# The 8-head attention layer of a graph kernel as a 4-stage pipeline, with destination rows from block loads and a one-hot product

## The chip, the cores and the metric

The kernel runs on one core of one Trainium2 chip. The metric is device time in microseconds (us); lower is better. Names of engines: PE is TensorE (matmuls), DVE VectorE, ACT ScalarE, POOL GpSimd, SP SyncE (a queue of transfers).

## The reference

A graph of 3125 nodes with 256 features and 53,125 edges, sorted by destination. Seven layers over the edges: one attention layer with 8 heads and an edge encoder (layer 0), three mean layers, one normalised sum, two attention layers with 4 heads. The change is in layer 0:

```
h = (x @ W.T).reshape(n, 8, 32)
h_src, h_dst = h[src], h[dst]
alpha = sum(h_src * a_src) + sum(h_dst * a_dst)          # per edge and head
enc = relu(edge_attr @ edge_W.T + edge_b).reshape(-1, 8, 32)
alpha = alpha + sum(enc * h_dst, axis=-1)
alpha = where(alpha >= 0, alpha, 0.2 * alpha)
ex = exp(alpha - segment_max(alpha, dst)[dst])
denom = segment_sum(ex, dst)
out = segment_sum(h_src * (ex / denom[dst])[..., None], dst)
```

## The kernel before

Edges are cut into tiles of 128, eight tiles make a group, and a layer is a loop over 52 groups (416 tiles). Each layer first has its table (one row per node: h, and for attention the source and destination scores) in DRAM; the stages between layers (node_pe, node_act, node_dve) build the next table. Semaphores order the engines, and each engine runs its own instructions in the order written.

Layer 0, per group: GpSimd gathers eight tiles of destination rows by node index (drows, L1367; one buffer of two halves) and eight tiles of source rows (rows, L1377; two buffers). TensorE multiplies edge attributes by the encoder's weights in f32 (encode, L470). VectorE's score_half takes relu times destination rows (L919), reduces over 32 columns a head (L924), adds the scores; step adds the source's score (L954, L956). Then the maximum over each run of equal destinations: TensorE turns the scores (L482), VectorE scans both ways (L964, L965), runs that cross a tile are carried over on one partition (L972 to L980, PE L486 and L492), the maxima are subtracted (L983 to L990), TensorE turns back (L495), ScalarE takes exp (L725, L727). VectorE weighs the source rows (messages, L905, one instruction a tile), TensorE multiplies them by a one-hot of the destination into feature-major sums (tile_sums, L404), with separate matmuls for the denominators (L408); VectorE adds the window of 128 nodes to acc and den (L840, L842). rescale_node (L850, L852) corrects the node that groups share. Everything of a group is done before the next one's chain begins, but for the encoder, the first half of the scores and the add.

Penalties (a large negative number where a run ends) are made per group by nine VectorE operations (L940 to L947). In the 4-head layers they are made once at the start and loaded from DRAM; those layers have four source buffers, a pipeline in which scores of group n = g + 1 are computed while group g is summed, and node-major sums: the one-hot is the stationary operand (L577), ScalarE copies the sums out and TensorE turns them. Their destination scores come from a one-hot of tile positions (turned_hots, L1012) times bf16 parts (L541).

Of the kernel before, what the change touches and what calls it, by code (L numbers as in the profile page):

```python
# [26 lines left out]
I32 = mybir.dt.int32  # L27
# [6 lines left out]
P = 128  # L34
# [25 lines left out]
LOADS = 25  # L60
# [18 lines left out]
def gnn_program(nc, a, out, stop):  # L79
    last_stage = NL - 1 if stop is None else stop  # L80
    ctx = ExitStack()
    with ctx:
# [20 lines left out]
        w_edge = sb("w_edge", [4, D])  # L103
# [21 lines left out]
        onehot = rows[:, 2 * T * TW:2 * T * TW + T * P].rearrange("p (t n) -> p t n", t=T)  # L125
        prod = rows[:, 2 * T * TW + T * P:2 * T * TW + T * P + 4 * D].rearrange("p (t d) -> p t d", t=4)
        msg = rows[:, 4 * T * TW - T * D:4 * T * TW].rearrange("p (t d) -> p t d", t=T)
        drows_all = sb("drows", [P, 2 * 4 * TW])
        drows = drows_all[:, :].rearrange("p (h t w) -> p h t w", h=2, t=4)
        high_row = drows_all[:, 0:2 * T * P].rearrange("p (h e) -> p h e", h=2)  # L130
# [3 lines left out]
        gat_pen_row = sb("gat_pen_row", [1, 4 * 4 * SLOTS])  # L134
        perm = sb("perm", [32, 2, 4, SLOTS])
        attr_all = sb("attr", [P, 2 * T * P])
        attr = attr_all[0:4, :].rearrange("p (h e) -> p h e", h=2)
# [8 lines left out]
        al2 = sb("al2", [P, 64])  # L146
        al3 = sb("al3", [P, 64])
        dseg = sb("dseg", [64, 2, P + 2], I32)
        marks = sb("marks", [1, 2, 2 * 8 * SLOTS], I32)
        pens = sb("pens", [64, 2, PENS])  # L150
        pen = pens[:, 0, 0:P + 1]
        pen_first = pens[:, 0, P + 1:2 * P + 1]
        pen_last = pens[:, 0, 2 * P + 1:3 * P + 1]
        pen_row = sb("pen_row", [1, 2 * 8 * SLOTS])
# [5 lines left out]
        carry_row = sb("carry_row", [1, 2 * 8 * SLOTS])  # L160
# [5 lines left out]
        ex8 = sb("ex8", [P, 2, T, 9])  # L166
        ex4 = sb("ex4", [P, 2, T, 4])
# [6 lines left out]
        in_tile = rT[0:NG, 0, T * P:2 * T * P]  # L174
        seg_of_tile = rT[0:TQ, 1, 0:4 * (P + 2)].bitcast(I32).rearrange("p (j w) -> p j w", j=4)
# [5 lines left out]
        enc_ps = [ps[:, p, 0:2 * D].rearrange("p (t d) -> p t d", t=2) for p in range(2)]  # L181
        sum_ps = [[ps[:, 2 + 2 * b + f, 0:P] for f in range(FC)] for b in range(2)]
        sums_ps = [ps[:, 2 + 2 * b:4 + 2 * b, 0:P] for b in range(2)]
        den_ps = ps[0:9, 4, 0:P]
        alT_ps = ps[0:64, 5, 0:P]
        carry_ps = ps[0:64, 5, P:P + 2]
        edge_ps = ps[0:1, 5, 192:320]
# [3 lines left out]
        ex_ps = [ps[:, 6 + p, 0:64] for p in range(2)]  # L191
# [4 lines left out]
        gat_den_ps = [ps[0:4, 2 + b, D:D + P] for b in range(2)]  # L196

        node_ps = [ps[:, 6 + b, 0:D] for b in range(2)]
        gat_node_ps = [ps[:, 6 + b, 0:D + 4] for b in range(2)]

# [4 lines left out]
        scores = {l: nc.dram_tensor(f"scores{l}", (NPAD + P, 4 * PARTS), BF16, kind="Internal").ap() for l in (5, 6)}  # L205
        near_rows = nc.dram_tensor("near_rows", (TILES, P * 4 * PARTS), BF16, kind="Internal").ap()
        in_tiles = nc.dram_tensor("in_tiles", (NG, T * P), F32, kind="Internal").ap()
        pen_ends = nc.dram_tensor("pen_ends", (2, TILES), F32, kind="Internal").ap()
# [7 lines left out]
        dst_landed = [sem("dst_landed0"), sem("dst_landed1")]  # L216
        rows_free = sem("rows_free")
        drows_free = sem("drows_free")
# [12 lines left out]
        enc_free = sem("enc_free")  # L231
# [26 lines left out]
        act_step = sem("act_step")  # L258
# [58 lines left out]
        def group_loop(eng, step, done=lambda: None, per=None, chain=None):  # L317

            step(0, 0, 0, True)
            if chain:  # L320
                chain.flat()
            with eng.Fori(0, NG // 2 - 1) as i:
                if chain:
                    chain.enter(i, 2 * per)
                step(2 * i + 1, i, 1, False)
                step(2 * i + 2, i + 1, 0, False)
                if chain:
                    chain.leave(NG // 2 - 1)
            step(NG - 1, NG // 2 - 1, 1, False)
            if chain:  # L330
                chain.flat()
# [1215 lines left out]
```

## Time and profile before

| | us |
|---|---|
| median of 3 runs (lowest, highest) | 5505.96 (5504.06, 5512.26) |
| profiled execution, own time | 5499.4 |
| its span | 5497.4 |
| PE busy | 3659.7 (67%) |
| POOL busy | 3368.4 (61%) |
| DVE busy | 2261.5 (41%) |
| ACT busy | 1017.6 (19%) |

Busy times are sums over the whole span, over stages with different limits; layer 0 lies between about 90 and 1170 us. An average says little on it: its own stretch has to be read. The mean granted clock of TensorE is 0.73 of full speed.

### The profile page before, as it was taken

To read this page: it belongs to the slowest core of one execution; us is meant where nothing else is said; L and a number is where in the kernel's file an instruction comes from. 1 tells how busy PE (TensorE), PEld (TensorE's weight loads), DVE (VectorE), ACT (ScalarE), POOL (GpSimd) and SP (SyncE) were. 2 spreads that over 40 slices of the span, in tenths; PEclk is the share of its full clock that TensorE was granted. 3 is DMA by queue.
4 is the path that set the end of the run, shared out by engine and by line. 5 is a ranking of instruction groups with operands and counts; after the bars stand their busy time and mean duration, and the time that the engine had idled before them with its cause. 6 is when DMAs were issued, how large, how long until landed. Compare 5 with 4: busy or idle time off the path is not lost.

```text
span 5497.4 us, 66855 instructions
## 1 busy us (share of the span) xinstructions
PE 3659.7 (67%) x16350; PEld 2685.2 (49%) x16351; DVE 2261.5 (41%) x6651; ACT 1017.6 (19%) x2763; POOL 3368.4 (61%) x3409
## 2 busy tenths in 40 slices
PE   4877887776666656656656655656487786577765
PEld 3666666654444444444444434444355554455543
DVE  2666666643222222222222232222265555555554
ACT  2222212222000110001000110000243332333332
POOL 3777777720777557773777217774277772777740
PEclk8666666666777887778777767776677777778775
DMA  3433333310333233332333113332255552555520
GB/s 125 113 112 112 112 112 112 112 45 29 105 105 104 83 95 104 104 105 75 104 104 105 46 32 105 104 105 73 69 148 139 143 139 58 148 146 149 147 80 19
DMA packets 332933, 553.52 MB, mean 101 GB/s; under 512 B 175666, under 2 KB 211562, under 8 KB 332306
## 3 DMA queue, kind: packets, MB, share of 16 engines
q0 software_dynamic: 160384, 449.20, 28.7%
q1 hardware_dynamic: 172386, 102.66, 6.9%
q14 instruction: 123, 1.01, 0.1%
q8 instruction: 40, 0.66, 0.1%
HBM read 521.42 MB, written 30.20 MB: 100 GB/s over the span
## 4 chain that ended last, share of the span: by engine, by line
POOL 43%; issue 19%; PE 18%; DVE 11%; DMA 4%; ACT 2%; DVEq 2%; SPq 0%; POOLq 0%; ACTq 0%
POOL rows L1377 40%; PE ps L701 3%; POOL drows L1367 3%; PE ps L577 2%; PE ps L470 2%; PE ps L688 2%; DMA drows<-table,dst_idx 2%; DMA rows<-table,src_idx 2%; PE ps L666 2%; PE ps L672 2%; DVE rows L905 1%; PE ps L650 1%; PE ps L678 1%; DVE rows L1057 1%; DVE inv L1158 1%
## 5 line engine op out<-in xcount | busy, mean ns | idle before, releaser
L1377 POOL DMA_INDIRECT rows<-table,src_idx x2912 | 2949.2, 1013 | 1449.8 <-issue 872.7
L414 PE MATMUL ps<-rows,attr 128*128 128x256 f32 x3328 | 1182.3, 532 | 770.5 <-DMA rows<-table,src_idx 504.6
L414 PEld LDWEIGHTS ps<-rows,attr 128*128 128x128 f32 x3328 | 904.7, 278 | 1014.8 <-DVE attr L833 565.9
L842 DVE TENSOR_TENSOR acc<-acc,ps 128x256 f32 x260 | 108.7, 418 | 1520.5 <-PE ps L421 1520.5
L1367 POOL DMA_INDIRECT drows<-table,dst_idx x416 | 394.8, 949 | 209.1 <-issue 116.7
L775 ACT ACTIVATE rows<-ps 128x256 f32<-128x256 f32 x208 | 79.9, 384 | 2061.0 <-PE ps L414 2061.0
L833 DVE TENSOR_SCALAR attr<-iota,local 128x128 f32<-128x128 f32 x1664 | 353.3, 301 | 199.7 <-issue 183.7
L470 PE MATMUL ps<-w_edge,attr 4*128 4x256 f32 x832 | 304.2, 524 | 81.0 <-DVEq L923 73.4
L577 PE MATMUL ps<-rows,attr 128*128 128x260 f32 x832 | 316.1, 532 | 29.5 <-DVE rows L1057 29.3
L577 PE MATMUL ps<-rows,w_roots 128*128 128x260 f32 x832 | 308.6, 521 | 26.7 <-DVE rows L1057 26.6
L404 PE MATMUL ps<-rows 128*128 128x128 f32 x1664 | 309.0, 371 | 0.0
L404 PEld LDWEIGHTS ps<-rows 128*128 128x128 f32 x1664 | 299.1, 283 | 1.3
L470 PEld LDWEIGHTS ps<-w_edge,attr 4*128 4x128 f32 x832 | 204.0, 257 | 141.7 <-DVEq L923 82.8
L1057 DVE TENSOR_TENSOR rows<-rows 128x1024 f32<-128x1024 f32 x208 | 250.2, 1203 | 2.4 <-ACT rows L752 1.3
L577 PEld LDWEIGHTS ps<-rows,attr 128*128 128x128 f32 x832 | 203.3, 262 | 85.7 <-DVE rows L1057 37.0
L577 PEld LDWEIGHTS ps<-rows,w_roots 128*128 128x128 f32 x832 | 199.2, 257 | 81.7 <-DVE rows L1057 35.5
L701 PE MATMUL ps<-w_table,rows 128*128 128x256 f32 (+2 forms) x700 | 189.4, 433 | 60.6 <-DVE rows L1182 36.5
L717 ACT ACTIVATE rows<-iota,local 128x128 f32<-128x128 f32 x416 | 127.1, 387 | 485.6 <-DVEq L879 485.6
L701 PEld LDWEIGHTS ps<-w_table,rows 128*128 128x128 f32 x700 | 149.5, 218 | 92.6 <-DVE rows L1182 37.5
L919 DVE SCALAR_TENSOR_TENSOR rows<-ps,drows 128x512 f32<-128x512 f32 x208 | 133.0, 678 | 70.3 <-DMA drows<-table,dst_idx 70.3
L742 ACT ACTIVATE w_roots<-iota,local 128x128 f32<-128x128 f32 x416 | 127.3, 388 | 186.5 <-DVEq L1100 186.4
L905 DVE TENSOR_TENSOR rows<-rows,ps 128x256 f32<-128x256 f32 x416 | 142.3, 413 | 46.3 <-ACT ps L727 46.3
(213 smaller groups left out, 4114.8 us busy)
## 6 DMA issues: line engine op xcount, KB each, us to landing
drows<-in_tiles SPq DMA_DIRECT2D x104, 512.0 KB
rows<-table,src_idx POOLq DMA_INDIRECT x2912
table<-rows SPq DMA_DIRECT2D x20, 640.0 KB, 3.3
drows<-table,dst_idx POOLq DMA_INDIRECT x416, 2.8
table<-rows SPq DMA_DIRECT2D x10, 660.0 KB, 3.4
pens<-pen_rows SPq DMA_DIRECT2D x104, 48.1 KB
table<-rows SPq DMA_DIRECT2D x5, 680.0 KB, 3.4
gat_pen_row<-pen_ends SPq DMA_DIRECT2D x208, 0.1 KB
```

The source lines that it names most:

```text
L404: ins = mm(sum_ps[par % 2 if kind == "sum" else 0][f], lhs[:, f * P:(f + 1) * P], hot, start=k == 0, stop=k == T - 1)
L414: ins = mm(node_ps[par % 2], sum_hot[:, par % 2, k, :], src_rows(l, par)[:, k, 0:D], start=k == 0, stop=k == T - 1)
L470: ins = mm(enc_ps[q][:, j, :], attr[:, par, k * P:(k + 1) * P], w_edge[:, :], start=True, stop=True)
L577: ins = mm(gat_node_ps[par], gat_hot[par][:, k, :], src_rows(l, b)[:, k, 0:D + H], start=k == 0, stop=k == T - 1)
L701: ins = mm(ps[:, b, 0:w], x[:, f, k * P:(k + 1) * P], w_table[s + 1][:, f, 0:w], start=f == 0, stop=f == 1)
L742: ins = nc.scalar.activation(gat_hot[par][:, k, :], iota[:, 0:P], ACT.Abs, scale=-1.0, bias=local[:, bass.ds(g * T + k, 1)])
L833: return V.tensor_scalar(hot, iota[:, 0:P] if w is None else iota[:, bass.ds(w * P, P)], local[:, bass.ds(g * T + k, 1)], None, ALU.is_equal)
L905: V.tensor_tensor(msg[:, k, :].rearrange("p (h d) -> p h d", h=H), src_rows(l, par)[:, k, 0:D].rearrange("p (h d) -> p h d", h=H), ex_ps[p ...
L919: products.append(ch.done(V.scalar_tensor_tensor(prod[:, 2 * q:2 * q + 2, :], enc_ps[q], 0.0, drows[:, hf, 2 * q:2 * q + 2, 0:D], ALU.max, ...
L1057: V.tensor_tensor(x[:, :, 0:D].rearrange("p t (h d) -> p t h d", h=H), x[:, :, 0:D].rearrange("p t (h d) -> p t h d", h=H), x[:, :, D:D + ...
L1367: pool.indirect_dma_start(drows[:, k // 4, k % 4, :], None, tables[l][:, :], bass.IndirectOffsetOnAxis(ap=dst_idx[:, g * T + k:g * T + k + ...
L1377: pool.indirect_dma_start(src_rows(l, par)[:, k, :], None, tables[l][:, :], bass.IndirectOffsetOnAxis(ap=src_idx[:, g * T + k:g * T + k + ...
```

## The change

In layer 0 only:

- Destination rows are no longer gathered. For each tile, SyncE reads the tile's first destination node into a register and loads the 128 table rows from there on (spans, 8 transfers of 136 KB a group). VectorE makes a one-hot of each edge's position in those 128 (turned_hots), and TensorE's product of it with the rows gives the destination rows in PSUM (h_ps, f32, 272 columns, one pair of tiles at a time).
- The encoder's operands are split into three bf16 parts each at the start (attr_parts, w_edge_parts), and all nine cross products are one matmul over 36 rows. ScalarE takes relu and copies to SBUF (encoded).
- Work is staged over four groups: positions and spans of group m + 1, scores (quarters q = 0 to 3 of two tiles) of m = g + 2, maxima of n = g + 1, sums of g. PE, ACT and DVE each have a new written order (step).
- Penalties come from the tables in DRAM, as in the 4-head layers. Messages are weighed in place in two instructions. Sums are node-major with the denominators as nine further columns (265 in all), copied by ScalarE and turned by TensorE.
- Source rows have four buffers. Clearing acc moves to behind the part stores. The mean and sum layers keep their instructions; only their semaphore counts change.

Cut to its core:

```diff
+ATTR = 4 * PAD_E // P
+ASIDE = 16 * (4 + 3 * 4)
 SUM_BUFS = 4
-ROW_BUFS = [2 if k[0] == "gat_edge" else SUM_BUFS for k in LAYERS]
+ROW_BUFS = [SUM_BUFS] * NL
...
+        h_ps = ps[:, 0:2, 0:TW]
...
+            def score_inputs(m, j, h, q):
+                par, turn = pair_of(j, h)
+                if q == 0:
+                    pe.wait_ge(attr_landed[par], 16 * (turn + 1))
+                if not (q == 0 and isinstance(m, int) and m == 0):
+                    pe.wait_ge(enc_copied, 4 * m + q)
+                for i in range(2):
+                    k = 2 * q + i
+                    ins = mm(enc_ps[:, i, :], attr[:, par, k * P:(k + 1) * P], w_enc[:, :], start=True, stop=True)
+                ins.then_inc(enc_ready, 1)
+                if q == 0:
+                    pe.wait_ge(edge_turned_ready, m + 1)
+                pe.wait_ge(span_landed[q], 32 * (m + 1))
+                if not (q == 0 and isinstance(m, int) and m == 0):
+                    pe.wait_ge(prod_ready, 4 * m + q)
+                for i in range(2):
+                    k = 2 * q + i
+                    ins = mm(ps[:, i, 0:TW], edge_turned[:, par, k, :], spans[:, k, :], start=True, stop=True)
+                ins.then_inc(h_ready, 1)
...
+            def step(g, h, j):
+                n = None if is_last(g) else g + 1
+                m = None if n is None or is_last(n) else n + 1
+                of_m = (m, *next_group(j, h, 2))
+                if n is not None:
+                    turn_scores(n)
+                if m is not None:
+                    score_inputs(*of_m, 0)
+                sums(g, j, 0, range(0, 4))
+                if n is not None:
+                    edges(n)
+                if m is not None:
+                    score_inputs(*of_m, 1)
+                sums(g, j, 1, range(4, 6))
+                if n is not None:
+                    carries(n)
+                if m is not None:
+                    score_inputs(*of_m, 2)
+                sum_tiles(j % 2, j, range(6, 8)).then_inc(node_ready, 1)
+                if n is not None:
+                    turn_back(n)
+                if m is not None:
+                    score_inputs(*of_m, 3)
+                if n is not None:
+                    rescales(n)
+                turn_sums(g, j)
...
+            def encoded(m, q):
+                at = 4 * m + q
+                act.wait_ge(enc_ready, at + 1)
+                if not (isinstance(at, int) and at < 2):
+                    act.wait_ge(prod_ready, at - 1)
+                nc.scalar.activation(enc[:, q % 2, :, :], enc_ps, ACT.Relu).then_inc(enc_copied, 1)
...
+            def turned_hots(x, j, h):
+                par, turn = pair_of(j, h)
+                dve.wait_ge(high_landed[par], 16 * (turn + 1))
+                V.tensor_scalar(edge_turned[:, par, :, :].rearrange("p t e -> p (t e)"), high_row[:, par, :], rank[:, 0:1],
+                                None, ALU.is_equal).then_inc(edge_turned_ready, 1)
+            def products(m, q):
+                at = 4 * m + q
+                dve.wait_ge(enc_copied, at + 1)
+                dve.wait_ge(h_ready, at + 1)
+                V.tensor_copy(er[:, 2 * q:2 * q + 2, :], h_ps[:, :, D + 8:D + 16]).then_inc(er_copied, 1)
+                V.tensor_tensor(prod[:, q % 2, :, :], enc[:, q % 2, :, :], h_ps[:, :, 0:D], ALU.mult).then_inc(prod_ready, 1)
+                dve.wait_ge(prod_ready, at + 1)
+                V.tensor_reduce(grid(al)[:, 2 * q:2 * q + 2, :], prod[:, q % 2, :, :].rearrange("p t (h d) -> p t h d", h=H),
+                                AX.X, ALU.add).then_inc(reduced, 1)
+            def edge_scores(n, b, h):
+                dve.wait_ge(reduced, 4 * n + 4)
+                dve.wait_ge(er_copied, 4 * n + 4)
+                ch.then(V.tensor_tensor(grid(al), grid(al), er[:, :, :], ALU.add))
+                rows_landed(dve, l, b, h)
+                ch.then(V.tensor_tensor(grid(al), grid(al), src_rows(l, b)[:, :, D:D + H], ALU.add))
+                V.scalar_tensor_tensor(al3[:, 0:TH], al[:, 0:TH], 0.2, al[:, 0:TH], ALU.mult, ALU.max).then_inc(al_ready, 1)
...
+            def step(g, h, j):
+                n = None if is_last(g) else g + 1
+                m = None if n is None or is_last(n) else n + 1
+                of_n, of_x = next_group(j, h, 1), next_group(j, h, 3)
+                if n is not None:
+                    edge_scores(n, *of_n)
+                messages(g, j, 0)
+                if not (isinstance(g, int) and g == 0):
+                    add_group(g - 1, (j - 1) % 2)
+                if n is not None:
+                    scans(n, *of_n)
+                if m is not None:
+                    products(m, 0)
+                messages(g, j, 1)
+                if m is not None:
+                    products(m, 1)
+                if n is not None:
+                    carry(n, of_n[0] % 2)
+                if m is not None:
+                    products(m, 2)
+                rescale_node(g, j % 2)
+                if n is not None:
+                    maxima(n, of_n[0] % 2)
+                if m is not None:
+                    products(m, 3)
+                    if not is_last(m):
+                        turned_hots(m + 1, *of_x)
...
-            def score_half(g, hf):
-
-                dve.wait_ge(dst_landed[hf], 64 * (g + 1))
-                products = []
-                for q in range(2):
-                    dve.wait_ge(enc_ready, g * T // 2 + 2 * hf + q + 1)
-                    products.append(ch.done(V.scalar_tensor_tensor(
-                        prod[:, 2 * q:2 * q + 2, :], enc_ps[q], 0.0, drows[:, hf, 2 * q:2 * q + 2, 0:D], ALU.max, ALU.mult)))
-                for q in range(2):
-                    ch.wait(products[q])
-                    dve.sem_inc(enc_free, 1)
-                    red = V.tensor_reduce(grid(al)[:, 4 * hf + 2 * q:4 * hf + 2 * q + 2, :],
-                                          prod[:, 2 * q:2 * q + 2, :].rearrange("p t (h d) -> p t h d", h=H), AX.X, ALU.add)
-                ch.then(red)
-                ch.then(V.tensor_tensor(grid(al2)[:, 4 * hf:4 * hf + 4, :], grid(al)[:, 4 * hf:4 * hf + 4, :],
-                                        drows[:, hf, :, D + 8:D + 16], ALU.add))
-                dve.sem_inc(drows_free, 1)
...
+            for k in range(PARTS):
+                for j in range(PARTS):
+                    at = 4 * (PARTS * k + j)
+                    sp.dma_start(attr_parts[at:at + 4, :].rearrange("c (b n) -> (c b) n", n=ATTR), attr_part[:, k, :]).then_inc(aside, 16)
+                sp.dma_start(w_edge_parts[k], w_edge_part[:, k, :]).then_inc(aside, 16)
+            sp.wait_ge(aside, ASIDE)
+            sp.dma_start(w_enc[:, :], w_edge_parts.rearrange("k c d -> (k c) d").unsqueeze(0).broadcast_to([PARTS, PARTS * 4, D])
+                         ).then_inc(aside, 16)
+            def edge_tables(x, h, par):
+                early = isinstance(x, int)
+                if not early:
+                    sp.wait_ge(edge_turned_ready, x - 1)
+                sp.dma_start(high_row[:, par, :], in_tiles[bass.ds(x, 1), :].partition_broadcast(P)).then_inc(high_landed[par], 16)
+                if not early:
+                    sp.wait_ge(enc_ready, 4 * x - 4)
+                sp.dma_start(attr[:, par, :], attr_parts[:, bass.ds(x * T * P, T * P)]).then_inc(attr_landed[par], 16)
+                for q in range(4):
+                    if not (early and x == 0):
+                        sp.wait_ge(h_ready, 4 * x + q - 3)
+                    for k in (2 * q, 2 * q + 1):
+                        node = sp.value_load(tile_base[0:1, bass.ds(x * T + k, 1)], min_val=0, max_val=NPAD - P)
+                        sp.dma_start(spans[:, k, :], tables[0][bass.ds(node, P), :]).then_inc(span_landed[q], 16)
+                sp.wait_ge(seg_free, x + 1)
+                sp.dma_start(pens[0:T * 8, par, :], pen_rows[bass.ds(x * T, T), :].unsqueeze(1).broadcast_to([T, 8, PENS])
+                             ).then_inc(seg_landed[par], 16)
+                for j in range(2):
+                    at = (2 * par + j) * 8 * SLOTS
+                    sp.dma_start(edge_pen_row[0:1, at:at + 8 * SLOTS].rearrange("o (h s) -> o h s", h=8)[:, :, 1 - j:SLOTS - j],
+                                 pen_ends[j:j + 1, bass.ds(x * T, T)].unsqueeze(1).broadcast_to([1, 8, T])
...
-                    if kind == "gat_edge":
-                        for k in range(T):
-                            if k % 4 == 0 and g > 0:
-                                wait_alone(pool, drows_free, 2 * g - 1 + k // 4)
-                            pool.indirect_dma_start(
-                                drows[:, k // 4, k % 4, :], None, tables[l][:, :],
-                                bass.IndirectOffsetOnAxis(ap=dst_idx[:, g * T + k:g * T + k + 1], axis=0)
-                                ).then_inc(dst_landed[k // 4], 16)
...
+            for rest, part_of in ((attr_rest, attr_part), (w_edge_rest, w_edge_part)):
+                for k in range(PARTS):
+                    ch.then(V.tensor_copy(part_of[:, k, :], rest))
+                    if k < PARTS - 1:
+                        ch.then(V.tensor_tensor(rest, rest, part_of[:, k, :], ALU.subtract))
```

## Rows read from the trace of the kernel before

**Rows 1.** The page: the chain of waits, by engine

```profile
POOL 43%; issue 19%; PE 18%; DVE 11%; DMA 4%; ACT 2%; DVEq 2%; SPq 0%; POOLq 0%; ACTq 0%
```

**Rows 2.** Stretches: us, busy us of PE PEld DVE ACT POOL, PEclk, DMA share, GB/s

```profile
600.00:700.00 100.00, 80.29 (x387) 65.77 (x385) 67.56 (x227) 21.73 (x70) 75.92 (x80) 0.66 0.40 112
...
4000.00:4400.00 400.00, 316.42 (x2153) 219.82 (x2152) 231.37 (x681) 156.63 (x481) 318.30 (x269) 0.77 0.53 142
```

**Rows 3.** Timeline, layer 0: start, busy us, instruction, idle before

```profile
90.44 1.11 POOL L1367 DMA_INDIRECT drows<-table,dst_idx  x1 [82.63 <-DMA table<-rows]
...
608.28 0.95 POOL L1377 DMA_INDIRECT rows<-table,src_idx  x1 [0.30 <-issue]
...
611.22 0.20 DVE L990 TENSOR_SCALAR rescale<-ps,segmax 8x1 f32<-8x1 f32 x1
...
1140.04 0.20 DVE L990 TENSOR_SCALAR rescale<-ps,segmax 8x1 f32<-8x1 f32 x1
...
1168.46 0.54 DVE L1156 TENSOR_SCALAR inv<-den,floor 9x640 f32<-9x640 f32 x1 [0.48 <-DVE acc L842]
```

**Rows 4.** Groups of layer 0, 600 to 803 us: busy us, mean ns, idle

```profile
L919 DVE SCALAR_TENSOR_TENSOR rows<-ps,drows 128x512 f32<-128x512 f32 x40 | 25.6, 678 | 12.4 <-DMA drows<-table,dst_idx 12.4
L924 DVE TENSOR_REDUCE al<-rows 128x16 f32<-128x512 f32 x40 | 25.2, 669 | 0.0
...
L987 DVE SCALAR_TENSOR_TENSOR segmax<-pens,ps,segmax 64x128 f32<-64x128 f32 x20 | 7.0, 350 | 9.0 <-PE ps L492 8.7
...
L964 DVE TENSOR_TENSOR_SCAN fwd<-pens,ps 64x128 f32<-64x128 f32 x10 | 4.1, 413 | 7.2 <-issue 7.2
L842 DVE TENSOR_TENSOR acc<-acc,ps 128x256 f32 x10 | 4.0, 403 | 0.0
...
L840 DVE TENSOR_TENSOR den<-den,ps 9x128 f32 x10 | 2.8, 276 | 7.7 <-PE ps L408 6.4 <-issue 1.4
```

**Rows 5.** Groups of a 4-head layer, 4100 to 4304 us

```profile
L1377 POOL DMA_INDIRECT rows<-table,src_idx x137 | 163.3, 1192 | 41.8 <-issue 40.2 <-DVEq L1101 1.5
...
L1057 DVE TENSOR_TENSOR rows<-rows 128x1024 f32<-128x1024 f32 x36 | 43.3, 1203 | 0.0
...
L1012 DVE TENSOR_SCALAR attr<-drows,rank 128x1024 bf16<-128x1024 f32 x17 | 12.5, 735 | 0.0
...
L1025 DVE TENSOR_TENSOR_SCAN fwd<-pens,ps 32x128 f32<-32x128 f32 x18 | 7.3, 408 | 8.7 <-issue 8.7
```

**Rows 6.** Timeline of a 4-head layer

```profile
4202.38 0.38 SPq L1288 DMA_DIRECT2D near<-near_rows  x1
...
4202.98 0.19 DVE L1019 TENSOR_TENSOR al<-ps,rows 128x32 f32<-128x32 f32 x1 [2.84 <-DMA rows<-table,src_idx]
...
4204.59 3.83 PE L577 MATMUL ps<-rows,w_roots 128*128 128x260 f32 x8 [0.67 <-DVE rows L1057]
...
4210.32 0.16 DVE L1066 TENSOR_TENSOR acc<-acc,resc_f 128x2 f32 x1 [0.65 <-issue]
```

**Rows 7.** Timeline of the start

```profile
30.73 0.94 DVE L1456 TENSOR_SCALAR rT<-rT 104x1540 f32<-104x1540 f32 x1
...
48.61 0.40 ACT L822 ACTIVATE rows<-ps 128x272 f32<-128x272 f32 x1 [1.42 <-PE ps L701]
...
55.66 0.40 ACT L822 ACTIVATE rows<-ps 128x272 f32<-128x272 f32 x1 [0.52 <-PE ps L701]
```

**Rows 8.** Short stretches of both layers, and TensorE's timeline in layer 0

```profile
605.00:606.00 1.00, 0.17 (x1) 0.17 (x1) 0.97 (x2) 1.00 (x1) 0.70 (x2) 0.50 0.37 118
618.00:619.00 1.00, 1.00 (x9) 1.00 (x9) 1.00 (x3) 0.00 (x0) 0.69 (x2) 0.72 0.23 57
4205.00:4206.00 1.00, 1.00 (x3) 0.76 (x3) 0.66 (x3) 0.74 (x3) 0.69 (x2) 0.50 1.19 262
...
603.58 0.27 PE L487 MATMUL ps<-ident,bwd 64*1 64x64 f32 x2
...
613.46 6.26 PE L404 MATMUL ps<-rows 128*128 128x128 f32 x32
```

More of the change, by code:

```diff
@@ L190, in gnn_program @@
         resch_ps = ps[0:8, 5, 388:389]
-        ex_ps = [ps[:, 6 + p, 0:64] for p in range(2)]
         er_ps = ps[:, 4, 0:4 * T]
@@ L315, in wait_alone, with pair_loop @@
             eng.sem_inc(passed, 1)
[L317 to L331, printed above, removed]
+        def pair_loop(eng, step):
+            for par in range(2):
+                step(par, 0, par)
+            with eng.Fori(1, NG // 2) as i:
+                for par in range(2):
+                    step(2 * i + par, i, par)
         def sum_loop(eng, step):
@@ L734, in gat_act @@
+            hot(0, 0, 0)
+            hot(0, 0, 1)
+            for q in range(4):
+                encoded(0, q)
+            for q in range(3):
+                encoded(1, q)
+            weights(0, 0)
+            encoded(1, 3)
+            rescales(0, 0)
+            gat_loop(act, step)
         def gat_act(act, l):
@@ new lines, in edge_dve @@
+            ch.then(V.memset(edge_row[:, :], 0.0))
+            ch.then(V.memset(edge_row[0:1, 0:HS].rearrange("o (h s) -> o h s", h=H)[:, :, 0:1], -BIG))
+            ch.then(V.memset(edge_row[0:1, HS:2 * HS].rearrange("o (h s) -> o h s", h=H)[:, :, T:SLOTS], -BIG))
+            turned_hots(0, 0, 0)
+            for q in range(4):
+                products(0, q)
+            turned_hots(1, 1, 0)
+            edge_scores(0, 0, 0)
+            scans(0, 0, 0)
+            products(1, 0)
+            products(1, 1)
@@ new lines, in edge_dve, with sum_dve, make_onehot, add_window @@
+            carry(0, 0)
+            products(1, 2)
+            maxima(0, 0)
+            products(1, 3)
+            turned_hots(2, 2, 0)
+            ch.flat()
+            stepping(dve, ch, step, EDGE_STEPS)
+            add_group(NG - 1, 1)
+        def sum_dve(dve, l, turns, sum_turns):
+            V = nc.vector
+            node_reg = dve.alloc_register(f"node{l}")
+            def make_onehot(g, k, w, par):
+                return V.tensor_scalar(sum_hot[:, par % 2, k, :], iota[:, 0:P] if w is None else iota[:, bass.ds(w * P, P)],
+                                       local[:, bass.ds(g * T + k, 1)], None, ALU.is_equal)
+            def add_window(node, par):
+                win = acc[:, :, bass.ds(node, P)]
+                return V.tensor_tensor(win, win, sums_ps[par % 2], ALU.add)
+            def add_group(g, par):
@@ L999, in gat_dve @@
+            hot_group(0, 0)
+            sum_loop(dve, step)
         def gat_dve(dve, l, ch, turns, sum_turns):
@@ L1503, in lay_out @@
     seg = np.stack([dst_p[t * P:t * P + P + 2] for t in range(TILES)])
-    ends, starts = dst_p[0::P][:TILES + 1], dst_p[1::P][:TILES + 1]
     o["dst_seg"] = seg
-    o["dst_seg8"] = np.repeat(seg, 8, axis=0)
-    o["dst_mark8"] = np.stack([np.concatenate([np.tile(m[g * T:g * T + T + 1], 8) for m in (ends, starts)]) for g in range(NG)])
     attr = np.asarray(edge_attr_3)
```

619 lines of the change are left out of this document (318 added, 301 removed).

## The prediction

> **What bounds the kernel now.** I read the page's chain of waits first [rows 1]: gather issues on GpSimd are its largest part, 43% of the span. Then the table of stretches [rows 2]: the 8-head stage (600 to 700 us stands for it) shows GpSimd at 76%, VectorE at 68% and TensorE at 80% with a granted clock of 0.66; none of the three has much room. The timeline of that stage gives its pace [rows 3]: L990 runs once per group, and 528.82 us between two of its starts 26 groups apart make **20.34 us a group**. One gather takes 0.95 us and 0.30 us of issue; 16 of them make 20.0 us. So GpSimd's 16 gathers set this stage, 52 groups long. Its first gather starts at 90.44 and its last group is closed at 1168.46, where L1156 begins.
>
> **What is taken away.** Eight of the 16 gathers, so GpSimd's own pace would be 8 × 1.25 = 10 us. The 4-head stage already has 8 gathers; their mean there is 1.19 us plus 0.31 us [rows 5], 12.0 us a group. Neither can set the new pace if something else needs more. So I add up VectorE, and then walk through its order of waits with TensorE.
>
> **VectorE's own work for one group** (durations from [rows 4, 5]). Scores of n: three dependent short operations, by L840's row at most 0.28 each, 0.75. Two halves of messages: 2 × 1.20 = 2.4. Adding the window: 0.28 + 0.40, overlapped, 0.6 (L840, L842); the register load and branch behind it left 7.2/10 and 8.7/18 us idle ahead of the scans (L964, L1025), take 0.5. Two scans of 0.41, overlapped, 0.73. Four quarters of products: a 16-column copy out of PSUM (no such row; between L1066's 0.16 for 2 columns [rows 6] and 0.28; take 0.16), a product like L919's 0.68, a reduction of 0.67: 1.45 with its self-wait, 5.8 in all. Carry: four short operations, overlapped, 1.0. Rescale, two of the smallest, 0.3. Maxima: two like L987, 0.70, and three short ones, 0.75, in all 1.45. One-hot of 1024 columns 0.73 (L1012; if f32 output cost what the multiply costs, 1.2). Sum **14.3 us**. Nine penalty operations and eight smaller messages go, and yet it is no less than before: 67.56/100 × 20.34 = 13.7 us.
>
> **TensorE's pieces.** Both levels of the clock are in the rows [rows 6, 7]: four tiles of sums (260 columns) take 3.83 us at 1.2 GHz. A pair of 272-column products is read from ScalarE's copies of the table build, which follow each pair: 0.40 busy + 0.52 idle = 0.92 us at 2.4 GHz, 0.40 + 1.42 = 1.82 at 1.2. Four tiles of sums at 2.4 GHz are then 1.8. The bf16 encoder has no row. Between nothing and the f32 price, about that of a sum of equal width (1.9 us a pair at 1.2 GHz), I take a quarter, 0.45, as one record replaces two and carries half the bits, and 0.2 at 2.4 GHz; as three pairs a step lie between handovers, the ends are 1.4 us a step less and 4.4 more. The one-hot products are new work: 8 × 0.46 to 0.91 = 3.7 to 7.2 us a group, about what the f32 encoder and the denominators' matmuls gave up.
>
> **The walk.** Both engines run in order, and the new order makes them hand over. Start at 0 with scores of n on VectorE (to 0.75). It goes on with messages, add, scans: free for product 0 at 3.8. TensorE: transpose to 1.2, quarter 0, four tiles of sums, edges (0.6 to 0.8), quarter 1. Three stalls follow on VectorE: product 1 waits for quarter 1; product 2 waits for quarter 2, which TensorE issues behind carries(n), which need VectorE's own carry(n); product 3 waits for quarter 3, which stands behind turn_back(n), which needs maxima(n). The last two waits cost, each step, a short product (0.3 to 0.6), encoder, one-hot pair and handovers.
> All at 2.4 GHz: quarter 1 is ready at 5.8, VectorE gets there at 6.45, no stall; products 1 end 7.9, carry 8.9, carries 9.3, quarter 2 at 10.4 (stall 1.6), maxima 13.7, turn back 14.1, quarter 3 at 15.2 (stall 1.6). 14.3 + 3.2 = **17.5 us**.
> All at 1.2 GHz: quarter 0 at 3.46, sums 7.3, edges 8.1, quarter 1 at 10.35: stall 4.0. Carry ends 12.9, quarter 2 at 15.85: stall 3.05. Maxima 19.15, quarter 3 at 21.85: stall 2.8. 14.3 + 9.85 = **24.1 us**.
> In between: in this stage before the change the clock stood at half (0.50) in 605 to 606, after TensorE had paused from 603.85, and rose within 618 to 619 (0.72), 5.3 us after it had begun to work without a pause at 613.4 [rows 8]. In the new step TensorE works without a pause from 0.85 to the middle of the step, so the clock rises at about 6.1: sums end 6.7, quarter 1 at 8.4 (stall 2.05), quarter 2 at 12.5 (1.65). It pauses for 1.7 us ahead of carries and over 2 us ahead of turn_back, so the clock is down for quarter 3 (2.8). 14.3 + 6.5 = 20.8; I take **21.0 us**. Straight interpolation agrees: 22.0 at a clock of 0.66, 20.5 at 0.77, as in the 4-head layer [rows 2].
>
> The Trainium skill, TensorE: Matmul & The Clock Gate, "HAM oscillation — how this bites in real kernels", says that bursts of matmuls with waits between them start each burst at the low clock. The trace agrees in part (0.50 at 605 after a pause, [rows 8]). By that rule alone the step would be the 24.1 us walk, a rival below.
>
> **Transfers and queues.** A group moves 2 × 1.11 MB of table rows, 0.52 MB of tile positions and 0.2 MB of the rest, 2.9 MB. One us of the 4-head layer moved 262 KB [rows 8], so 11 us, hidden under 21. SyncE issues 13 transfers a group. An issue there takes 0.38 us, and VectorE's idle ahead of L1066, 0.65, holds a register load [rows 6]. With 0.15 for the address, 8 × (0.38 + 0.15 + 0.65) + 5 × 0.9 (guessed high) = 14 us, hidden under 21; it would bind from a load of 1.5 us up. Sources are gathered four groups ahead, so the 2.84 us wait for rows of L1019 [rows 6] has no counterpart.
>
> **The sum.** Start: one more load of 0.85 MB at the same rate, 3 us; the bf16 split on VectorE, three copies and two subtractions of 1664 columns ahead of the score columns, 5 to 10 us by L1456's rate (0.94 us for 1540 columns) [rows 7] and L1057's (1.2 for 1024), small operations 2 us; twelve part stores (3.8 MB) keep SyncE from the first table store by about 3. Together +16 (11 to 20): first transfers at 106.5. Clearing acc moves to where VectorE waits for the table (ScalarE is still copying it at 55.66 [rows 7]), nothing; without that cover it would be some 7 us (6656 columns at L1057's rate). Filling the pipeline: land 3, four quarters of group 0 one by one 4 × 3.2 = 13, then a step without messages 19: loop at 141.5. 50 steps × 21.0 = 1050; the last two, with less in them, 22. End at 1213.5 instead of 1168.5: **+45 us**. The other stages keep their work. The profiled run took 5499.4 us with a span of 5497.4; the median is 5505.96, 6.6 above. 5499.4 + 45 + 6.6 = **5551 us**. Equal to before at a step of 21.0 − 45/50 = 20.1.
>
> **The rivals.**
> *Clock stays up (decides below 20.1 us a step).* TensorE is handed more continuous work per step, and the 4-head layer is granted 0.77 [rows 2]. Against: it pauses at three fixed places. At 18.6 us a step: 5551 − 120 = 5431; at 17.5, 5376.
> *Clock stays down.* 24.1 us: 5551 + 155 = 5706; partly, 23: 5651. For it: the same pauses; against: over 10 us of unbroken work.
> *The waits hide* and VectorE's 14.3 us sets the pace, the change doing what its pipeline looks like: 5551 − 335 = 5216. Against: carries and turn_back stand ahead of quarters 2 and 3 in TensorE's order.
> *SyncE becomes the bound:* with a load of 1.8 us, 8 × 2.33 + 4.5 = 23 us, 5651. For it: no register load of SyncE is in the trace; against: VectorE's 0.65.
>
> **Chances.** Forecast case, steps of 19.9 to 22.5: 0.46, a fifth of it within 0.2% of before, its own range 5500 to 5625. Clock up 0.26, clock down 0.17, waits hide 0.06, SyncE 0.05. The range 5385 to 5695 leaves out the waits-hide case and the outer ends of the clock cases. 0.2% (11 us, 0.22 us a step) is about what a measurement of this kernel can tell from no change. Faster: 0.26 + 0.06 + a little of the forecast case, 0.35; same 0.09; slower 0.56.
>
> **What would show it.** Starts of L990's successor 21 us apart; GpSimd busy under half in the stage; VectorE idle 1.6 to 3 us ahead of each of products 1, 2 and 3, ended by TensorE; TensorE idle ahead of carries and turn_back; granted clock 0.65 to 0.75. Wrong if VectorE waits for nothing (pace near 14), if it waits for spans (transfers or SyncE late), or if the clock is over 0.8.

## The result: slower, and by three times the forecast

The changed kernel takes 5639.01 us (median of 8 runs, 5636.5 to 5646.94) against 5510.68 us (5500.6 to 5515.04) for the kernel before on the same chip: 1.0238 times as long, 95% interval 1.0227 to 1.0249. The forecast was 5551 us, 45 us more than before; it came out 128 us more by these medians. The profiled executions stand 137.4 us apart, 5636.76 against 5499.4 us. That is 9 us more than the medians, the chance of two single executions; the rest of this section divides the 137.4.

The page of the changed kernel, where [rows 1] was read: the chain of waits, by engine and by line.

```profile
POOL 40%; PE 26%; issue 17%; DVE 10%; DMA 3%; DVEq 2%; ACT 1%; SPq 0%; POOLq 0%; ACTq 0%
POOL rows L1545 40%; PE ps L447 6%; PE ps L765 3%; PE ps L483 3%; DMA rows<-table,src_idx 2%; PE ps L752 2%; PE ps L730 2%; PE ps L736 2%; PE ps L438 1%; DVE norm L969 1%; PE ps L641 1%; PE ps L714 1%; PE ps L742 1%; DVE segmax L1009 1%; PE ps L477 1%
```

TensorE's share of the chain went from 18% to 26%. The first new line in it is L447, the pair of 272-column products that brings the one-hot product (four records, two tiles) to VectorE. GpSimd's 40% lies in the other layers.

The table of stretches, 800 us of the changed stage, where [rows 2] was read (us, busy us of TensorE, its weight loads, VectorE, ScalarE, GpSimd, granted clock, DMA share, GB/s):

```profile
200.00:1000.00 800.00, 607.39 (x2223) 381.28 (x2224) 455.92 (x1167) 250.83 (x671) 281.52 (x281) 0.70 0.44 130
```

GpSimd fell from 76% to 35%, so the gathers are no longer the bound; VectorE is busy 57% of the time, TensorE 76%, at a granted clock of 0.70, inside the forecast's 0.65 to 0.75.

The answer to [rows 3]: L1012 is the successor of L990, once a group; beside it VectorE's copy at L968, the first operation of each of the four products of a group (count, min/median/max ns, first and last start), with what its idle time waited for.

```profile
L1012 DVE TENSOR_SCALAR rescale<-ps,segmax x52: 197/197/197, 139.0 to 1276.9; 8x1 f32<-8x1 f32 x52
```

```profile
L968 DVE COPY er<-ps x208: 173/174/176, 111.0 to 1266.0; 128x16 f32<-128x16 f32 x104
its engine sat idle before it (us, times) until:
  PE ps L447: 419.5, 197
```

(1276.9 − 139.0) / 51 = **22.31 us a group**, forecast 21.0. VectorE is busy 455.92 / 800 × 22.31 = 12.7 us of it and waits 419.5 / 52 = 8.07 us ahead of the products. By position, mean over the groups between 200 and 1240 us: 0.35 us ahead of product 0, 2.54 ahead of 1, 2.50 ahead of 2, 2.62 ahead of 3, in all 8.0.

The timeline of one group (start, busy us, instruction, idle before):

```profile
708.75 0.22 DVE L978 TENSOR_TENSOR al<-al,er 128x64 f32<-128x64 f32 x1
...
709.91 0.60 PE L438 MATMUL ps<-w_enc,norm 36*128 36x256 bf16 x2
710.45 2.18 PE L447 MATMUL ps<-rT,attr 128*128 128x272 f32 x4
...
715.47 0.39 PE L438 MATMUL ps<-w_enc,norm 36*128 36x256 bf16 x2
715.79 1.18 PE L447 MATMUL ps<-rT,attr 128*128 128x272 f32 x4
...
717.08 0.17 DVE L968 COPY er<-ps 128x16 f32<-128x16 f32 x1 [1.72 <-PE ps L447]
...
719.11 0.26 DVE L1001 COPY carry_th<-carry_row 1x128 f32<-1x128 f32 x1
719.52 0.36 PE L467 MATMUL ps<-one,carry_th 1*64 1x1 f32 x4 [1.66 <-DVE carry_th L1001]
719.81 0.58 PE L438 MATMUL ps<-w_enc,norm 36*128 36x256 bf16 x2
720.32 2.18 PE L447 MATMUL ps<-rT,attr 128*128 128x272 f32 x4
...
722.61 0.17 DVE L968 COPY er<-ps 128x16 f32<-128x16 f32 x1 [3.23 <-PE ps L447]
```

and the granted clock beside it, of the us in which each starts or ends (columns as above):

```profile
709.00:710.00 1.00, 0.41 (x2) 0.22 (x3) 0.97 (x3) 0.00 (x0) 0.00 (x0) 0.50 0.41 107
712.00:713.00 1.00, 1.00 (x4) 0.78 (x3) 0.81 (x4) 0.89 (x4) 0.63 (x1) 0.50 0.04 8
713.00:714.00 1.00, 1.00 (x6) 0.86 (x5) 0.96 (x2) 0.00 (x0) 0.70 (x2) 0.97 0.80 291
...
719.00:720.00 1.00, 0.48 (x6) 0.41 (x6) 0.38 (x2) 0.00 (x0) 0.94 (x1) 0.94 0.81 245
720.00:721.00 1.00, 1.00 (x4) 0.56 (x3) 0.00 (x0) 0.57 (x1) 0.76 (x1) 0.50 0.84 213
```

The reader is to see three things. In this group the clock is up (0.97) from 713 to 720 only; quarter 1 runs in that stretch and takes 1.61 us from its encoder (715.47) to VectorE's copy (717.08). TensorE then pauses 1.66 us for carry_th, the clock falls, and quarter 2 takes 2.80 us (719.81 to 722.61; its wait of 3.23 us is the longest of all the groups between 200 and 1240 us). And quarter 2 starts 0.70 us behind VectorE's carry_th (719.11), because it stands behind L467 in TensorE's queue: VectorE, done with its carry, has nothing to do until it comes.

Where the 137.4 us lie: the first gather starts at 103.03 instead of 90.44, +12.6. L1310, which stands where L1156 stood [rows 3], starts at 1287.18 instead of 1168.46: **+118.7** in all at the end of the stage (forecast +45). Behind the stage the distance stays between 111.9 and 118.7 us, by the first table stores of the later layers, and is 117.2 when the last layer stores its table. The last layer adds 21. Its first table store and its first output store (timeline of SyncE's queue; before, then after):

```profile
4615.55 0.41 SPq L375 DMA_DIRECT2D table<-rows  x1
...
5352.34 141.69 SPq L369 DMA_DIRECT2D out_x<-rows  x5
```

```profile
4732.79 0.41 SPq L381 DMA_DIRECT2D table<-rows  x1
...
5490.59 141.04 SPq L375 DMA_DIRECT2D out_x<-rows  x5
```

736.8 us became 757.8, 21 more: the distance is 138.2 at the first output store and 137.4 at the end, 18.7 more than behind the changed stage. What became longer there is GpSimd's gathers, over these two stretches (before; after):

```profile
L1377 POOL DMA_INDIRECT rows<-table,src_idx x416 | 470.0, 1130 | 129.2 <-issue 120.1 <-DVEq L1101 9.1
```

```profile
L1545 POOL DMA_INDIRECT rows<-table,src_idx x416 | 492.8, 1185 | 126.8 <-issue 120.1 <-DVEq L1266 6.7
```

492.8 against 470.0 us for the same 416 gathers is 22.8 more. In the 4-head layer ahead of it they take 1.169 us each against 1.170 before, so the change did not touch them there.

### The profile page after: what moved, and what is told of

Same layout as the page of the kernel before. It is cut to its first block, busy times and chain, and to the rows that moved or that the text cites. A ratio compares the mean times of both kernels' runs of the same rounds, so it can differ in the third digit from the quotient of the medians.

```text
span 5635.0 us, 66719 instructions
## 1 busy us (share of the span) xinstructions
PE 3719.1 (66%) x15466; PEld 2565.1 (46%) x15467; DVE 2217.3 (39%) x5990; ACT 1159.4 (21%) x3023; POOL 2998.7 (53%) x2993
## 4 chain that ended last, share of the span: by engine, by line
POOL 40%; PE 26%; issue 17%; DVE 10%; DMA 3%; DVEq 2%; ACT 1%; SPq 0%; POOLq 0%; ACTq 0%
POOL rows L1545 40%; PE ps L447 6%; PE ps L765 3%; PE ps L483 3%; DMA rows<-table,src_idx 2%; PE ps L752 2%; PE ps L730 2%; PE ps L736 2%; PE ps L438 1%; DVE norm L969 1%; PE ps L641 1%; PE ps L714 1%; PE ps L742 1%; DVE segmax L1009 1%; PE ps L477 1%
## 5 line engine op out<-in xcount | busy, mean ns | idle before, releaser
L1125 DVE TENSOR_TENSOR acc<-acc,ps 128x256 f32 x208 | 87.7, 422 | 1513.0 <-PE ps L569 1513.0
L447 PE MATMUL ps<-rT,attr 128*128 128x272 f32 x832 | 357.0, 569 | 2.8 <-DVE norm L969 1.5
L483 PE MATMUL ps<-rows,rT 128*128 128x265 f32 x832 | 305.2, 519 | 1.0 <-DVE rows L1020 1.0
L483 PEld LDWEIGHTS ps<-rows,rT 128*128 128x128 f32 x832 | 224.2, 270 | 65.3 <-issue 1.5
L447 PEld LDWEIGHTS ps<-rT,attr 128*128 128x128 f32 x832 | 191.7, 255 | 95.5 <-issue 62.2
L794 ACT ACTIVATE rT<-ps 128x512 f32<-128x512 f32 x208 | 124.2, 597 | 466.9 <-PE ps L438 465.7
L968 DVE COPY er<-ps 128x16 f32<-128x16 f32 x208 | 36.3, 174 | 420.2 <-PE ps L447 419.5
L730 PE MATMUL ps<-rows,mean_w 128*128 128x512 f32 (+1 forms) x160 | 86.6, 717 | 110.5 <-DVE rows L1339 44.0
L569 PE MATMUL ps<-ident,rows 128*128 128x128 f32 x416 | 91.1, 301 | 100.6 <-ACT rows L884 100.6
```

Source lines behind the costliest of these rows:

```text
L447: ins = mm(ps[:, i, 0:TW], edge_turned[:, par, k, :], spans[:, k, :], start=True, stop=True)
L483: ins = mm(edge_node_ps[par], edge_hot[par][:, k, :], src_rows(l, b)[:, k, 0:D + H + 1], start=k == 0, stop=k == T - 1)
L730: ins = mm(wide(0)[:, lo:lo + n], mean_w[:, :], v[:, f, lo:lo + n], start=f == 0, stop=f == 1)
L794: nc.scalar.activation(enc[:, q % 2, :, :], enc_ps, ACT.Relu).then_inc(enc_copied, 1)
```

## Experiments

The theory after this reading: the cost comes from where TensorE's queue puts quarters 2 and 3, behind products that need VectorE's last answer. The clock falls in the same pauses and makes each such hand-over (the time from one engine's work to the start of the engine that waits for it) dearer. The rivals: the low clock alone, wherever the quarters stand; the transfers of the spans and SyncE's register loads.

**Quarter 2 ahead of the carries.** Only TensorE's order changes:

```
                 sums(g, j, 1, range(4, 6))
-                if n is not None:
-                    carries(n)
                 if m is not None:
                     score_inputs(*of_m, 2)
+                if n is not None:
+                    carries(n)
```

> TensorE's order alone is changed: quarter 2 of the scores of m is issued ahead of carries(n) instead of behind it. If the order of hand-overs sets the step (22.31 us in the changed kernel), VectorE's idle of about 3.2 us ahead of product 2 goes and carries(n) comes about 1 us later than before: 2 to 2.5 us a step less, 51 steps, 100 to 130 us less than the changed kernel's 5639, so 5510 to 5540. If TensorE's amount of work or its clock sets the step, the wait only moves to another place: within 20 us of 5639. If spans or SyncE are late: no change.

Measured: 5496.73 us, 1.0001 times before (0.9991 to 1.0011), below the 5510 to 5540 expected:

```profile
L1012 DVE TENSOR_SCALAR rescale<-ps,segmax x52: 197/197/198, 138.1 to 1135.9; 8x1 f32<-8x1 f32 x52
```

19.56 us a group; waits ahead of the products 0.34, 2.50, 0.06, 2.28, clock 0.76 from 200 to 1000 us. The one move gives back 2.75 us a group and the whole loss against before.

**Quarter 3 ahead of the turning back.** On TensorE score_inputs(3) goes ahead of turn_back(n), on ScalarE the copy of the encoder's result ahead of weights(n):

```
-                if n is not None:
-                    turn_back(n)
                 if m is not None:
                     score_inputs(*of_m, 3)
                 if n is not None:
+                    turn_back(n)
                     rescales(n)
...
-                if n is not None:
-                    weights(n, b)
                 if m is not None:
                     encoded(m, 3)
                 if n is not None:
+                    weights(n, b)
                     rescales(n, b)
```

> TensorE issues quarter 3 ahead of turn_back(n), and ScalarE copies its encoder part ahead of the weights of n. By the hand-over theory the 2.8 to 3.1 us ahead of product 3 go, and the end of the step (rescales, turned sums) comes later on TensorE, which costs part of it: 2 to 3 us a step, 100 to 150 us less than 5639, so 5490 to 5540. By the amount-of-work theory: within 20 us of 5639.

Measured: 5507.46 us, 1.0024 (1.0014 to 1.0035); 19.89 us a group, clock 0.78. Of the wait ahead of product 3, 2.62 us, 0.2 is left.

**Both.**

> Both moves. By the hand-over theory VectorE keeps only its stall ahead of product 1 (1.7 to 2.6 us) and its own 14.3 us; TensorE is busy about 17 us of each step, so TensorE's work becomes the bound: 17 to 18 us a step, 5639 - 51 x 4.3 to 5.3 = 5370 to 5420, below the kernel before. If the clock falls less because TensorE pauses less, the lower end. By the amount-of-work theory no more than 20 us is gained.

Measured: 5382.04 us, **0.9801** (0.9782 to 0.982): faster than before, by about 2%. The row of one instruction a group, and the stretch:

```profile
L1010 DVE TENSOR_SCALAR rescale<-ps,segmax x52: 197/197/198, 138.6 to 1030.7; 8x1 f32<-8x1 f32 x52
```

```profile
200.00:1000.00 800.00, 691.68 (x2876) 430.12 (x2875) 581.99 (x1500) 315.26 (x864) 367.16 (x367) 0.80 0.57 168
```

17.49 us a group; products 2 and 3 wait for next to nothing, product 1 still for 1.7 to 3.3 us, 2.76 in the mean. The two moves give 2.75 + 2.42 = 5.17 us alone and 4.82 together. So the pipeline's parts are worth having, and the place of two calls in one queue decided the sign.

**Quarter 1 too, ahead of the edges.**

```
-                if n is not None:
-                    edges(n)
                 if m is not None:
                     score_inputs(*of_m, 1)
+                if n is not None:
+                    edges(n)
```

> Quarters 2 and 3 moved as in the run of both, and quarter 1 ahead of edges(n) too. VectorE's last stall, about 1.7 us ahead of product 1, shrinks by the edges' 0.8 us, and edges(n) are still ready before carry(n) because product 1 takes 1.5 us. By the hand-over theory 0.5 to 0.8 us a step less than that run's 17.5: 25 to 40 us less than its 5382, so 5340 to 5360. If VectorE's and TensorE's work or the loop's ends already set it: within 10 us of 5382.

Measured: 5402.26 us, 0.9826 (0.981 to 0.9843); 17.68 us a group, clock 0.79. The expectation (5340 to 5360) missed. The wait for quarter 1 did become 0.8 us shorter, 1.91 in the mean (1.6 to 2.3), but 1.1 us came up ahead of product 2, whose quarter now stands behind edges that wait for VectorE's scans. The wait was moved, not removed.

**Spans from fixed rows.** SyncE reads no register and loads rows 0 to 1023 of the table for every group, so the destination rows are those of other nodes:

```
-                        node = sp.value_load(tile_base[0:1, bass.ds(x * T + k, 1)], min_val=0, max_val=NPAD - P)
-                        sp.dma_start(spans[:, k, :], tables[0][bass.ds(node, P), :]).then_inc(span_landed[q], 16)
+                        sp.dma_start(spans[:, k, :], tables[0][k * P:(k + 1) * P, :]).then_inc(span_landed[q], 16)
```

> SyncE loads the same block of 128 table rows for tile k of every group, without reading the first node into a register, so the destination rows are those of wrong nodes; all instructions of the other engines stay. If spans came late (SyncE's register loads, about 1 us each), the step gets shorter, by up to 2 us and 100 us in all. By the hand-over theory nothing waits for spans: within 15 us of 5639.

Measured: 5625.88 us, 1.0236 (1.0219 to 1.0254), the same ratio as the changed kernel's, and 22.34 us a group. SyncE is out. From one span's issue to the next it takes 1.18 us with a register load between them and 0.38 without (medians of both traces), so eight take 9.4 us a group, as the prediction put it.

**The encoder back in f32.** attr and w_enc are four f32 rows, as they came; the split at the start stays.

```
-        w_enc = sb("w_enc", [4 * PARTS * PARTS, D], BF16)
+        w_enc = sb("w_enc", [4, D])
...
-        attr = norm[0:4 * PARTS * PARTS, T * P:2 * T * P].bitcast(BF16).rearrange("p (b e) -> p b e", b=2)
+        attr = norm[0:4, T * P:3 * T * P].rearrange("p (b e) -> p b e", b=2)
```

> The encoder's bf16 parts are undone: four f32 rows times four, instead of 36 bf16 rows; the split at the start stays. A pair then costs TensorE about 1.0 us at 2.4 GHz and 1.9 at 1.2, instead of 0.3 and 0.6, and the encoder stands in each of the three hand-overs on VectorE's way. By the hand-over theory 0.9 to 1.3 us for each of three quarters and something for the fourth: 3 to 4.5 us a step, 150 to 230 us more than 5639. By a theory in which only TensorE's total counts with the bound at VectorE or transfers: within 30 us.

Measured: 5904.28 us, 1.0738 (1.072 to 1.0756), 27.52 us a group, clock 0.68; waits 1.82, 3.41, 3.71, 4.30. The direction is the expected one, the size is above it: 5.2 us a group more instead of 3 to 4.5, and more than the 4.4 that the prediction had as its bound for three pairs. The waits ahead of the products hold all of it, 13.2 against 8.0, and product 0 has a share (+1.5).

**Products that nobody reads, in the pauses.** Ten bf16 products of 240 columns ahead of the carries and fourteen ahead of the turning back, into unused columns:

```
+            def keep_busy(count, b):
+                for _ in range(count):
+                    mm(ps[:, 6 + b, TW:TW + 240], w_enc[:, 0:P], w_enc[:, 0:240], start=True, stop=True)
...
+                    keep_busy(10, 1 - j % 2)
                     carries(n)
...
+                    keep_busy(14, 1 - j % 2)
                     turn_back(n)
```

> The changed kernel with idle work added on TensorE alone: ten bf16 products of 240 columns ahead of carries(n) and fourteen ahead of turn_back(n), in the pauses where it waits for VectorE (1.7 us and 1.9 to 2.7 us in the changed kernel), into PSUM columns that nobody reads. They take 0.1 us each at 2.4 GHz and 0.2 at 1.2. By the clock theory (the pauses bring the clock down, and the low clock makes the hand-overs dear) the granted clock in the layer rises from 0.70 to over 0.85, each quarter takes 1.3 instead of 2.3 us to reach VectorE, and the kernel gets faster by 50 to 130 us than its 5639, though it does more. If the clock is not what the waits hang on, the added products only delay: slower by 0 to 100 us.

Measured: 5600.83 us, 1.0191 (1.0173 to 1.0208); 21.62 us a group, clock 0.77. Extra work makes this kernel about 26 us faster than the changed one by the two ratios to before, where 50 to 130 us and a clock over 0.85 were expected. The clock still fell (0.50 in 709 to 711 and 716 to 721 us), and in the order as it stands at least 1.7 to 2.1 us of wait stay ahead of each of products 1 to 3 in every group. The changed kernel's own groups say the same: where quarter 2 ran at 2.4 GHz, VectorE still waited 2.05 us for it, and 2.99 where it ran at 1.2. So most of such a wait is the order's, and the low clock adds about 0.9 us to it.

**Both remedies:** the order with quarters 2 and 3 moved, and six and ten such products ahead of carries and turning back.

> The kernel with quarters 2 and 3 moved ahead, plus 6 unused bf16 products of 240 columns ahead of the carries' products and 10 ahead of the turning back. Theory (what is left of TensorE's pace there is the low clock after its pauses): the granted clock of 200 to 1000 us goes above 0.80 and the time to 5310 to 5370 us. Rival (the fillers cost what they take, since quarter 1 is the only hand-over left and it lies behind no filler): 5382 to 5440 us, the clock at 0.80 to 0.85.

Measured: 5340.73 us, **0.9719** (0.9703 to 0.9735), the best of the study.

```profile
L1017 DVE TENSOR_SCALAR rescale<-ps,segmax x52: 196/197/197, 138.4 to 985.8; 8x1 f32<-8x1 f32 x52
```

```profile
200.00:1000.00 800.00, 735.18 (x3758) 479.28 (x3756) 611.34 (x1568) 327.44 (x902) 349.10 (x364) 0.90 0.58 168
```

16.62 us a group, 0.87 less than without the fillers; the clock went from 0.80 to 0.90, TensorE is busy 92%. VectorE waits 2.2 us a group ahead of its products, nearly all of it for quarter 1 (0.4 to 3.2, 1.93 in the mean), and its own 12.7 us a group are as before.

**The last layer's 21 us.** First 512 unused bytes a partition ahead of the gathered rows, so that they lie elsewhere in SBUF:

```
+        spare = sb("spare", [P, 128])
```

> An unused tensor of 512 bytes a partition stands ahead of rows in SBUF, so that rows lies where it lay before the change. The second 4-head layer, whose instructions did not change, took 737 us before and 758 after (from its table's first store to the output's first store). If the place of rows in SBUF does that, the layer goes back to about 737 and the kernel to about 5620. If not, within 5 us of 5639.

Measured (two runs): 5635.26 us, 1.0248 (1.0228 to 1.0269), the stretch 754.5 us. Then the two new DRAM tensors behind the old ones:

```
+        pen_ends = nc.dram_tensor("pen_ends", (2, TILES), F32, kind="Internal").ap()
+        pen_rows = nc.dram_tensor("pen_rows", (TILES, PENS), F32, kind="Internal").ap()
         attr_parts = nc.dram_tensor("attr_parts", (4 * PARTS * PARTS, PAD_E), BF16, kind="Internal").ap()
         w_edge_parts = nc.dram_tensor("w_edge_parts", (PARTS, 4, D), BF16, kind="Internal").ap()
-        pen_ends = nc.dram_tensor("pen_ends", (2, TILES), F32, kind="Internal").ap()
-        pen_rows = nc.dram_tensor("pen_rows", (TILES, PENS), F32, kind="Internal").ap()
```

> The changed kernel with its two new DRAM tensors declared last, so that the four before them lie about where they lay (3 KB of unused rows of each score table stay away). If the 19 us that the last layer lost are the places of tensors in DRAM, the stretch from the first store of its table to the first store of the output takes 737 us and the time falls to 5605 to 5622 us. If they are not, the stretch stays at 753 to 758 us and the time at 5630 to 5645 us.

Measured: 5632.14 us, 1.025 (1.0233 to 1.0267), the stretch 752.5 us (4728.00 to 5480.47). Neither place alone is the cause. Not tested are the SBUF places of the other tensors and 3 KB of unused rows that each score table had in DRAM before the change and lacks in every run here. All eleven kernels with the changed first stage show 752 to 758 us in this stretch, whatever their first stage takes, and gathers of 1.174 to 1.185 us in the mean; before shows 736.8 and 1.130 in its one profile. That this profile is no accident is seen from the first experiment: its first stage is closed at 1146.17 us, 22.3 us earlier than before's, and yet the medians of the two kernels are the same (5496.73 and 5496.24 us). Why stays open.

## Why the direction was right and the size wrong

**Own work of VectorE, 14.3 us:** right. Group time less waits ahead of products is 22.31 − 8.0 = 14.3; 12.7 of it busy, 1.6 small gaps. The same difference is 14.3 to 14.4 us in all ten runs above, from 16.62 to 27.52 us a group: whatever an experiment changed, it changed those four waits and nothing else on VectorE's way.

**Start, +16:** +12.6, inside 11 to 20. The three 1664-column copies took 1.01 us each and the two subtractions 1.89 each, 6.8 in all.

**SyncE and the transfers hidden:** right (fixed spans); in the changed kernel TensorE waited for a span once, 1.3 us. 130 GB/s × 22.31 us = 2.9 MB a group, as summed.

**Break-even at 20.1 us a group:** right for the stage. The kernel at 19.56 us a group closes it 22.3 us earlier than before, which puts equality at 20.0; the whole kernels are equal at 19.56 because the last layer takes those 22 us back.

**The step that failed: the price of a pair at a hand-over, "0.40 busy + 0.52 idle = 0.92 us at 2.4 GHz, 0.40 + 1.42 = 1.82 at 1.2", with 0.2 and 0.45 for its encoder.** That is 1.12 and 2.27 us from the encoder's start to VectorE. The group shown has 1.61 (715.47 to 717.08) and 2.80 (719.81 to 722.61): 0.5 more at either clock. The encoder is 0.32 and 0.51 of it, start to start, and the four records of L447 are 1.18 and 2.18 with 0.11 until the copy. The copies of the table build [rows 7] follow each other while TensorE streams; their distance is what one more pair takes, not what a reader waits for who stands behind its first record to its last. The trace of before had that price too, at 2.4 GHz, ahead of the first copy of a series (each tile there is four records of 272 columns as well):

```profile
53.52 4.85 PE L701 MATMUL ps<-w_table,rows 128*128 128x272 f32 x20 [3.07 <-ACT rows L785]
54.74 0.40 ACT L822 ACTIVATE rows<-ps 128x272 f32<-128x272 f32 x1 [1.27 <-PE ps L701]
55.66 0.40 ACT L822 ACTIVATE rows<-ps 128x272 f32<-128x272 f32 x1 [0.52 <-PE ps L701]
```

The first copy starts 1.22 us behind TensorE's first record, the next one 0.92 behind the first.

Everything up to quarter 1 was walked well: over the 46 groups between 200 and 1240 us, sums begin 3.7 us behind VectorE's scores (3.46 forecast) and edges at 6.8 (6.7). Quarter 1 reaches VectorE at 9.2 (8.4): 0.5 of that lateness is its pair, the rest mostly the edges, which take 0.85 us.

Worked through position by position, with the clock read from each pair's busy time (1.18 or 2.18): quarter 1 was at 2.4 GHz in all groups, as forecast, and its wait 2.54 against 2.05, the 0.5 of the pair. **Quarter 2** was assumed up ("quarter 2 at 12.5 (1.65)"); it was up in 19 of 46 groups, with a wait of 2.05, down in 20, with 2.99, and in 7 the clock fell in the middle of the pair: 2.50 against 1.65, half pair and half clock. The pause ahead of carries was sized right, 1.65 us in the mean, but its effect was not: in the group shown the granted clock went from 0.94 to 0.50 behind it. Quarter 3 was assumed down and was so in half of the groups (23 of 46, a wait of 3.11); the others waited about 2.1: 2.62 against 2.8, the clock giving back what the pair took. Product 0 waits 0.35 against nothing; its quarter ran at the low clock in all 46 groups. In all 8.0 against 6.5 us, **+1.5 us a group**, or 22.3 against 20.8, which the prediction rounded to 21.0. The 1.31 left make 66 us over 50 groups; filling and draining took some 11 more than summed, the start 3 less. That is +118.7 against +45 at the end of the stage.

**What no step held: the last layer.** What lies behind the changed stage makes 18.7 us of the profiled difference. "The other stages keep their work" is true of their instructions and not of their time; why stays open.

**The rivals.** "Clock stays down", with its partial form at 23 us and 5651 us, came closest in time: 5639. It was not that walk either: its waits were 4.0, 3.05 and 2.8. "SyncE becomes the bound" gave 5651 us too, by a mechanism that the fixed spans exclude. "Clock stays up" and "the waits hide" did not come about in this order; with quarters 2 and 3 moved and the fillers the clock is 0.90 and one wait of some 2 us is left, 16.62 us a group. The Trainium skill (TensorE: Matmul & The Clock Gate, "HAM oscillation — how this bites in real kernels") was weighed as holding in part. The trace bears that out: quarter 2, behind a pause of under 2 us, ran at the low clock in 20 of 46 groups, and in 18 of those the clock fell only after its pair had begun; it kept the high one in 19. But the section tells of waits that are longer than this kernel's pauses of 1.65 and 2.07 us, so the prediction's "By that rule alone" took from it more than it says; that the clock also fell behind pauses this short is this trace's finding.

## What to carry to other kernels

In a software pipeline of two in-order engines, look in each queue for work of a later group that stands behind an instruction needing the other engine's last answer; such a call costs a whole hand-over a group, and moving two of them here was worth 4.3% (0.9801 against 1.0238) with no operation changed. Price a hand-over from its producer's first start to its reader's start, at both levels of the clock, and not from the distance of streamed results: here that was 0.5 us short in each of three hand-overs a group, most of the forecast's error. A check on such a reading: take the named waits off the time of a group; if what is left stays the same from run to run, the named waits hold all that the runs changed. Where TensorE must pause for another engine, cheap products without a reader can pay for themselves, if they stand where it would idle.

## What the runs showed that was not expected

Fillers raised the granted clock by 0.07 and 0.10 in the stage and made two kernels faster, though TensorE had more to do. Yet TensorE still lost its clock once where its longest pause had been 0.4 us. One-us stretches of the kernel with both remedies:

```profile
709.00:710.00 1.00, 0.60 (x7) 0.44 (x5) 0.96 (x3) 0.22 (x1) 0.06 (x1) 1.00 0.71 219
710.00:711.00 1.00, 0.96 (x9) 0.63 (x8) 0.93 (x4) 0.21 (x2) 0.00 (x0) 1.00 0.79 211
711.00:712.00 1.00, 0.79 (x4) 0.42 (x5) 1.00 (x2) 0.03 (x1) 0.00 (x0) 1.00 0.60 170
712.00:713.00 1.00, 1.00 (x4) 0.77 (x4) 0.76 (x3) 0.64 (x2) 0.00 (x0) 0.66 0.39 130
713.00:714.00 1.00, 1.00 (x4) 0.78 (x3) 0.94 (x4) 1.00 (x4) 0.31 (x1) 0.50 0.02 1
714.00:715.00 1.00, 1.00 (x3) 0.77 (x3) 0.97 (x2) 0.21 (x1) 0.69 (x2) 0.50 0.62 229
715.00:716.00 1.00, 1.00 (x4) 0.78 (x3) 1.00 (x2) 0.00 (x0) 0.89 (x1) 0.64 0.62 203
716.00:717.00 1.00, 1.00 (x9) 0.28 (x7) 0.30 (x1) 0.00 (x0) 0.81 (x1) 1.00 0.93 332
```

TensorE worked 0.60, 0.96 and 0.79 of the three us ahead, in short products that wait for VectorE and ScalarE, and then ran at half clock in 713 to 715, though it was busy throughout. Its four tiles of sums took 3.15 us there, quarter 1 stands behind them, and VectorE waited 2.55 us for it at 718.85.
